# Fewer idle products at the head, an earlier first turn, QKV weights on another queue, and biases and rotary masks moved into idle time

### Which function is being tuned?

```python
# block 0: mod = silu(t_emb) @ ada_w + ada_b
x = x + gate_sa * self_attn(ln(x) * (1 + scale_sa) + shift_sa)       # 16 heads of 8
x = x + cross_attn(ln(x), context, key mask)
x = x + gate_ff * mlp(ln(x) * (1 + scale_ff) + shift_ff)             # gelu
# block 1: m = silu(mod) @ w_ada + b_ada, nine parts
h = ln(x) * (1 + sc_msa) + sh_msa
x = x + g_msa * (window_attn(h) @ w_so + b_so)      # windows of 64, rolled by 32
h = ln(x) * (1 + sc_mca) + sh_mca
x = x + g_mca * (topk_cross_attn(h, ctx, 16) @ w_co + b_co)
x = x + g_mlp * swiglu(ln(x) * (1 + sc_mlp) + sh_mlp)
# block 2: nine parts from cond @ adaLN_W
q, k = rope(h @ Wq), rope(h @ Wk)
x = x + g_msa * (attn(q, k, v, attn_mask) @ attn_out_W)
x = x + g_x * (cross_attn(...) @ co_W);  x = x + g_mlp * mlp(...)
# block 3: prototype attention, three experts with a softmax router, a sigmoid gate
return x + g * (routed @ out_w + out_b)
```

### What does the change do?

- Head: six idle products in place of ten; one in place of three between the condition products and the first transpose; two new ones after the transpose, ahead of the first projection. The QKV weights of block 0 (192 KB) are loaded by ScalarE's queue, behind x, instead of by SyncE's.
- The padding of the third value tile is written by GpSimd ahead of its first gates instead of by VectorE at the head. Where two condition columns are read, VectorE adds the bias and the one in one operation for each column.
- Window attention: two of five idle products and the one ahead of the output product go; the bias products stand behind the idle ones after the scores. The second half of the normalised output covers 96 columns instead of 128.
- Top attention: the bias products take the place of two idle ones ahead of the third transposes; the turn of the reciprocal sums stands behind most of the values.
- Rotary attention: the four products that open the score banks with the mask stand ahead of the projection, two of them ahead of the transpose, in place of three idle ones.

```diff
--- before.py
+++ after.py
@@ -181,7 +181,7 @@
         OT = sb("OT", [P, P])
         rsum = sb("rsum", [P, NCH, CH])
         ON = sb("ON", [P, P])
-        ONT = sb("ONT", [P, SHIFT + P])
+        ONT = sb("ONT", [P, P])
         sums = sb("sums", [P, CH, NCH])
         half_w = sb("half_w", [P, CH, WIN // 2])
         half_t = sb("half_t", [P, 2, 2, CH, 8])
@@ -247,7 +247,7 @@
             return {n: sem(n) for n in names}
 
 
-        ready = flags("silu", "zeros", "consts", "ident2", "centring", "x_init", "pads",
+        ready = flags("silu", "zeros", "consts", "ident2", "centring", "x_init", "pads", "pads2",
                       "row_zeros", "first_row", "masks", "rope_w", "x_copied",
                       "x_saved")
 
@@ -258,7 +258,7 @@
                      "fold_kept", "so0_kept", "co0_kept", "out1_kept", "out2_kept", "m2_0_kept", "m2_1_kept",
                      "m2_2_kept", "proto_kv_kept", "proto_w_kept", "values_kept", "e2o_a_kept", "e2o_b_kept",
                      "cols2_copied")
-        cols_sum = flags("cols_sum0", "cols_sum1", "cols_sum2", "cols_sum3")
+        cols_sum = flags("cols_sum1", "cols_sum2")
         gates_ready = [sem(f"gates_ready{l}") for l in range(3)]
 
         stats_done, aggr_done = sem("stats_done"), sem("aggr_done")
@@ -410,7 +410,6 @@
         def _(sp):
             sp.dma_start(FIRST[:, :], first).then_inc(loaded["first"], 16)
             sp.dma_start(W[0][:, 0:W0_QKV], w_dram[0][:, 0:W0_QKV]).then_inc(loaded["w0_ada"], 16)
-            sp.dma_start(W[0][:, W0_QKV:W0_MID], w_dram[0][:, W0_QKV:W0_MID]).then_inc(loaded["w0_qkv"], 16)
             sp.dma_start(W[0][:, W0_MID:W0_REST], w_dram[0][:, W0_MID:W0_REST]).then_inc(loaded["w0_mid"], 16)
             sp.dma_start(masks_u[:, :], masks).then_inc(loaded["masks"], 16)
             sp.dma_start(CT[:, :], ctx_t).then_inc(loaded["context"], 16)
@@ -438,6 +437,11 @@
                 pool.wait_ge(var_ready.sem, var_ready.count(p))
                 pool.tensor_tensor(rstd[:, :], var_eps[:, :], minus_half[:, :], ALU.pow).then_inc(rstd_done.sem, 1)
 
+            def value_pads2():
+                pool.memset(VC[2][:, :, :, HD + 1:], 0.0)
+                pool.memset(VC[2][:, :, 0, 0:HD + 1], 0.0)
+                pool.memset(VC[2][:, :, 1:, HD:HD + 1], 1.0).then_inc(ready["pads2"], 1)
+
             def centring():
                 pool.wait_ge(loaded["first"], 16)
                 pool.tensor_copy(ID2[:, :].rearrange("p (t q) -> p t q", t=2),
@@ -529,6 +533,7 @@
                     norm(p)
                 if p == 0:
                     centre_x()
+                    value_pads2()
                     gates(0)
                 if p == 2:
                     gates(1)
@@ -553,6 +558,7 @@
         @block.scalar
         def _(act):
             act.dma_start(X0[:, :], x).then_inc(loaded["x"], 16)
+            act.dma_start(W[0][:, W0_QKV:W0_MID], w_dram[0][:, W0_QKV:W0_MID]).then_inc(loaded["w0_qkv"], 16)
             act.wait_ge(ready["pads"], 1)
             act.activation(table_probe[:, 1:2], table_probe[:, 0:1], ACT.Silu)
             act.wait_ge(loaded["first"], 16)
@@ -689,6 +695,7 @@
                 act.wait_ge(made["kv2_made"], 1)
                 for j in range(CH):
                     act.activation(KMC[2][:, j, :], bank(BK, 0, NC), ACT.Copy, scale=heads[:, j:j + 1])
+                act.wait_ge(ready["pads2"], 1)
                 act.activation(VC[2][0:NC, :, 1:, 0:HD], bank(BK, P, 2 * P, NC).rearrange(
                     "p (c j d) -> p c j d", c=NCH, d=HD), ACT.Copy).then_inc(kept["kv2_kept"], 1)
                 act.activation(K3[:, :], bank(BK, 256, 256 + NC), ACT.Copy, scale=SCALE3)
@@ -876,7 +883,7 @@
                               stop=True).then_inc(made["proto_w_made"], 1)
                 if p == 6:
                     values_hidden(BSET, 3, NHB).then_inc(made["values_made"], 1)
-                    idle(2, BXT)
+                    open_masked(0, 2)
                 if p == 7:
                     m2_products(2, 0, BQ)
                     m2_products(2, 2, BSET).then_inc(made["m2_2_made"], 1)
@@ -1059,12 +1066,14 @@
                         pe.wait_ge(kept["cols0_kept"], 1)
                     open_scores(p)
                     pe.wait_ge(kept["m2_0_kept" if p == 1 else "m2_2_kept"], 2)
+                if p == 0:
+                    idle(2, 0)
                 if PHASES[p] == ROPE:
-                    idle(1, 0)
+                    open_masked(2, NCH)
                     pe.wait_ge(kept["values_kept"], 1)
                 project(p)
                 if PHASES[p] == ROPE:
-                    open_masked(p)
+                    open_masked_turned(p)
                 elif p == 1:
                     out_products(0, "co", BXT, 0).then_inc(made["co0_made"], 1)
                 else:
@@ -1108,13 +1117,16 @@
                     idle(3, BXT)
                 project_out(p)
 
-            def open_masked(p):
+            def open_masked(c0, c1):
 
                 pe.wait_ge(ready["masks"], 4)
-                for c in range(NCH):
+                for c in range(c0, c1):
                     pe.matmul(bank(c, 0, CH * P), ident_b[:, :],
                               self_mask_b[:, :].unsqueeze(1).broadcast_to([P, CH, P]), start=True, stop=False,
                               skip_group_check=True)
+
+            def open_masked_turned(p):
+
                 for c in (2, 1, 3):
                     if c == 2:
                         pe.wait_ge(rope_mult.sem, rope_mult.count(p, 1))
@@ -1133,7 +1145,8 @@
                 pe.wait_ge(kept["fold_kept"], 1)
                 idle(2, 0)
                 scores(p)
-                idle(5, BQ)
+                idle(3, BQ)
+                attention_biases(p)
                 pe.wait_ge(wexp_done.sem, wexp_done.count(p, 1))
                 transposes(p, 0)
                 idle(2, BK)
@@ -1156,8 +1169,6 @@
                 turn_over(p)
                 pe.wait_ge(pt_last_ready[1].sem, pt_last_ready[1].count(p))
                 values(p, 3, stop=True, j0=2)
-                attention_biases(p)
-                idle(1, BXT)
                 add_output(p)
 
             def top_attention(p):
@@ -1194,7 +1205,8 @@
                 pe.wait_ge(sel_ready.sem, sel_ready.count(p, 2))
                 transposes(p, 1)
                 idle(4, 1)
-                idle(5, 1)
+                attention_biases(p)
+                idle(3, 1)
                 pe.wait_ge(kept["e2o_a_kept"], 1)
                 pe.wait_ge(sel_last.sem, sel_last.count(p, 1))
                 transposes(p, 2)
@@ -1204,14 +1216,13 @@
                 last_transposes(p, 0)
                 pe.wait_ge(sel_last.sem, sel_last.count(p, 3))
                 last_transposes(p, 1)
-                turn_over(p)
                 pe.wait_ge(pt_ready[2].sem, pt_ready[2].count(p))
                 values(p, 2)
                 pe.wait_ge(pt_last_ready[0].sem, pt_last_ready[0].count(p))
                 values(p, 3, j1=2)
+                turn_over(p)
                 pe.wait_ge(pt_last_ready[1].sem, pt_last_ready[1].count(p))
                 values(p, 3, stop=True, j0=2)
-                attention_biases(p)
                 add_output(p)
 
             def mlp(p):
@@ -1293,12 +1304,12 @@
                     ins.then_inc(expert_done, 1)
 
             pe.wait_ge(ready["zeros"], 1)
-            idle(10, 0)
+            idle(6, 0)
             pe.wait_ge(loaded["first"], 16)
             pe.wait_ge(loaded["w0_ada"], 16)
             pe.wait_ge(ready["silu"], 1)
             cols(0, "ada", 0, 2, BSET).then_inc(made["ada0_made"], 1)
-            idle(3, BXT)
+            idle(1, 0)
             for p, kind in enumerate(PHASES):
                 weights_for(p)
                 if kind == PROTO:
@@ -1323,7 +1334,7 @@
             dve.memset(table_probe[:, 0:1], 0.0).then_inc(ready["pads"], 1)
 
             def value_pads():
-                for v in [V, *VC]:
+                for v in (V, VC[0], VC[1]):
                     dve.memset(v[:, :, :, HD + 1:], 0.0)
                     dve.memset(v[:, :, 0, 0:HD + 1], 0.0)
                     ins = dve.memset(v[:, :, 1:, HD:HD + 1], 0.0 if v is VC[1] else 1.0)
@@ -1352,8 +1363,13 @@
                     dve.tensor_tensor(dst, wide_cols(src, 4)[:, 2:4], vcol(l, name, 0, n),
                                       ALU.add).then_inc(kept["gates0_kept"], 1)
                     return
-                i = {"ada0": 0, "cols0": 3, "cols1": 1}[step]
-                done = cols_sum[f"cols_sum{i}"]
+                if n == 2:
+                    src = wide_cols(src, 2, src_at)
+                    dve.tensor_tensor(dst[:, 0:1], src[:, 0:1], vcol(l, name), ALU.add)
+                    dve.scalar_tensor_tensor(dst[:, 1:2], src[:, 1:2], 1.0, vcol(l, name, 1), ALU.add,
+                                             ALU.add).then_inc(kept[f"{step}_kept"], 1)
+                    return
+                done = cols_sum["cols_sum1"]
```

(3 more changed lines are left out.)

### What did one profiled run look like?

The page is one execution under the profiler, slowest core; times in us unless marked ns, Lnnn a source line. Parts: engine busy times, 40 slices in busy tenths (PEclk is TensorE's granted clock), DMA queues, the critical chain, the costliest instruction groups (busy, mean ns, idle before and its releaser), DMA issues.

```text
span 111.4 us, 2380 instructions; the slowest of 8 cores (110.2 to 111.4 us)
## 1 busy us (share of the span) xinstructions
PE 100.0 (90%) x895; PEld 72.9 (65%) x895; DVE 56.2 (50%) x247; ACT 58.8 (53%) x175; POOL 23.1 (21%) x61
## 2 busy tenths in 40 slices
PE   6979999999988989999889789898999899998980
PEld 2447987679884547559555559266755676796870
DVE  6516864463123794279999445254632343012372
ACT  5612813297355672426779445392814296458660
POOL 6700202000234060200996520110001000113000
PEclk9999999999999999999999999999999999999999
DMA  3799999995000000000000000000000000000000
GB/s 92 114 269 325 342 304 373 334 323 230 12 0 0 9 0 0 0 0 0 6 0 6 0 0 0 0 0 6 0 0 0 6 0 0 0 6 3 0 0 24
DMA packets 1884, 7.75 MB, mean 70 GB/s; under 512 B 464, under 2 KB 1232, under 8 KB 1488
## 3 DMA queue, kind: packets, MB, share of 16 engines
q1 hardware_dynamic: 1728, 7.53, 21.6%
q10 hardware_dynamic: 144, 0.07, 0.2%
HBM read 7.53 MB, written 0.07 MB: 68 GB/s over the span
## 4 chain that ended last, share of the span: by engine, by line
PE 56%; issue 14%; ACT 13%; POOL 8%; DVE 7%; ACTq 0%; POOLq 0%; DVEq 0%
PE PS L800 8%; PE PS L804 7%; PE PS L976 4%; POOL rstd L439 4%; PE PS L1227 3%; PE PS L1006 3%; ACT HT L584 3%; PE PS L955 3%; PE PS L817 3%; PE PS L1015 3%; ACT E L654 2%; DVE MX L1458 2%; PE PS L894 2%; PE PS L985 2%; ACT square L567 2%
## 5 line engine op out<-in xcount | busy, mean ns | idle before, releaser
L800 PE MATMUL PS<-zero_b 128*128 128x512 bf16 x68 | 21.4, 425 | 0.9 <-POOL zero_b L428 0.9
L439 POOL TENSOR_TENSOR rstd<-var_eps,minus_half 128x1 f32<-128x1 f32 x10 | 5.6, 558 | 52.0 <-ACT square L567 52.0
L1458 DVE TENSOR_REDUCE MX<-PS 128x4 f32<-128x512 f32 (+2 forms) x20 | 9.8, 545 | 6.3 <-PE PS L955 5.7
L800 PEld LDWEIGHTS PS<-zero_b 128*128 128x128 bf16 x68 | 7.4, 115 | 6.2 <-issue 3.3
L562 ACT ACT_TABLE_LOAD x8 | 10.3, 1283 | 0.1
L627 ACT ACTIVATE E<-PS,MX 128x128 f32<-128x128 f32 (+2 forms) x24 | 6.0, 342 | 7.5 <-DVE MX L1458 7.5
L976 PE MATMUL PS<-FIRST,MX 128*128 128x128 f32 (+1 forms) x48 | 7.1, 278 | 0.6 <-DVE MX L1458 0.5
L584 ACT ACTIVATE HT<-PS,AG 128x128 f32<-128x128 f32 x8 | 3.7, 458 | 5.9 <-PE PS L894 5.9
L985 PE MATMUL PS<-FIRST,E 128*77 128x128 f32 (+1 forms) x34 | 5.6, 280 | 1.0 <-POOL E L482 0.6
L572 ACT ACTIVATE XN<-PS,rstd 128x128 f32<-128x128 f32 x9 | 3.3, 368 | 6.0 <-POOL rstd L439 6.0
L976 PEld LDWEIGHTS PS<-FIRST,MX 128*128 128x128 f32 (+1 forms) x48 | 5.2, 141 | 1.6 <-DVE MX L1458 1.6
(11 more groups left out here) (289 smaller groups left out, 226.8 us busy)
## 6 DMA issues: line engine op xcount, KB each, us to landing
W<-in_w SPq DMA_DIRECT2D x1, 2052.5 KB, 22.2
W<-in_w SPq DMA_DIRECT2D x1, 1920.0 KB, 13.7
W<-in_w SPq DMA_DIRECT2D x1, 1600.0 KB, 17.2
W<-in_w SPq DMA_DIRECT2D x1, 768.0 KB, 8.2
W<-in_w SPq DMA_DIRECT2D x1, 320.0 KB, 5.9
W<-in_w SPq DMA_DIRECT2D x1, 192.0 KB, 5.3
W<-in_w SPq DMA_DIRECT2D x1, 128.0 KB, 3.4
TABLES<-in_tables SPq DMA_DIRECT2D x1, 128.0 KB, 13.9
```

The source lines that it names most:

```text
L439: pool.tensor_tensor(rstd[:, :], var_eps[:, :], minus_half[:, :], ALU.pow).then_inc(rstd_done.sem, 1)
L800: pe.matmul(bank(at, 0, 512), zero_b[:, :].broadcast_to([P, P]), zero_b[:, :].broadcast_to([P, 512]), start=True, stop=True)
L1458: dve.tensor_reduce(MX[:, c, :], bank(c, 0, CH * n).rearrange("p (h k) -> p h k", h=CH), AX.X, ALU.max, negate=True).then_inc(max_done.sem, 1)
```

### What were the times without the change?

| | us |
|---|---|
| median of 3 runs (lowest to highest) | 113.07 (113.02 to 113.17) |
| the profiled execution's own time | 113.22 |
| its span in the profile | 111.4 |
| TensorE busy, matmul | 100.0 (90% of the span) |
| VectorE busy | 56.2 (50%) |
| ScalarE busy | 58.8 (53%) |
| GpSimd busy | 23.1 (21%) |
| chain that ended last: TensorE / issue / ScalarE / GpSimd / VectorE | 56% / 14% / 13% / 8% / 7% |
| 68 idle products, busy | 21.4 |

### What did the forecast say?

TensorE was taken to bound the head, its products leading the chain of waits. Gains of 0.75 (head), 0.15 (window), 0.35 (top) and 0.4 us (rotary) sum to 1.65 us, giving 111.5 us, range 110.6 to 113.2 us.

### Faster or slower?

The kernel now needs 0.57% more time.

| | before | after |
|---|---|---|
| median of 20 runs, us | 113.06 (112.70 to 113.25) | 113.65 (113.14 to 114.62) |
| ratio | 1 | 1.0057, 95% interval 1.0042 to 1.0073 |
| profiled execution, span of the slowest core | 111.4 | 111.9 |
| spans of the eight cores | 110.2 to 111.4 | 109.0 to 111.9 |

One of the twenty runs of the change (121.36 us) and one of the ten with the later start further down (120.39 us), in which the cores of one die show a granted clock of 0.84 to 0.93, count in the medians and are left out of ranges and ratios.

What follows compares the result with a forecast made beforehand.

Steps and rivals of the forecast that it cites:

- the head was to gain 0.75 us: Head: fewer idle products let the transpose start 0.7 us earlier; 0.75 us gained if QKV weights land before 7.2 us.
- The rival: Head: gap in TensorE's work at 3.5 to 4.7 us delays its clock; first scores 1.9 us longer; chance of slower 0.13.
- The load term: Head: condition weights land between 4.6 and 5.0 us, as another load shares the engines; their products end 0 to 0.4 us earlier.
- The later stages: Behind the head: window attention gains 0.15 us, top attention 0.35 us, rotary attention 0.4 us.
- that gate: Rotary attention: with 0.86 us of masks ahead of the projection, the masked keys gate next, which leaves 0.4 us.

Runs made afterwards that it cites:

- the later start: Changed kernel with its six idle products held back until GpSimd's last constant is written, started at 2.7 us instead of 0.9 us: 112.87 us, ratio 0.9994.

### Why was the prediction wrong?

The prediction was 111.5 us; measured were 113.65 us, against 113.06 us before.

- **The step that failed: the head was to gain 0.75 us.** It reasoned that four idle products less would let the condition products end up to 0.4 us earlier, and that one idle product in place of three behind them would let the transpose of the first normalised x (the turn) start 0.7 us earlier. On the slowest core the condition products ended 0.45 us later instead (6.19 to 6.64 us), the turn started 0.19 us earlier (7.25 to 7.06 us), the projection 0.15 us later (7.98 to 8.13 us), the scores ended 0.93 us later (11.18 to 12.11 us) and the self attention 0.95 us later (17.86 to 18.81 us). It ended later on five cores of eight.
- **The main cause is TensorE's clock, held back by a new pause.** Six idle products end at 3.6 us, and the condition weights land between 4.1 and 5.4 us. Behind this pause of 0.5 to 1.8 us the clock reached 2.4 GHz only between 8.4 and 10.3 us on five cores, where all eight had it by 7.1 us before; on the other three it had come by 5.3 us in spite of the pause. Two cores of one execution of the changed kernel show the price: cores 4 and 2 began the condition products at 5.29 and 5.45 us, behind pauses of 1.66 and 1.82 us, the first at the full clock and the second not, and their self attention ended at 16.80 and 18.81 us. On the five cores the four condition products took up to 1.20 us instead of 0.60 to 1.06 us, pairs of projections up to 0.76 us instead of 0.49 us, the first scores up to 1.65 us instead of 1.15 us. With ten idle products and all else of the change kept the kernel took 112.08 us, 1.6 us less than the change and 1.1 us less than before. With the same six products held back so that they end where the weights land it took 112.87 us, so the pause costs, not the missing four products; that the second time is 0.8 us above the first goes with the later start. With six idle products in place of ten as the only edit to the kernel before, it took 115.61 us, and there the two cores with a pause of only 0.15 us ended 2.6 us or more ahead of the other six.
- **The two rates.** The Trainium skill, TensorE: Matmul & The Clock Gate, section "What's actually happening", says that the array's clock is gated on how busy the engine has lately been, and that half rate is its idle state. By that rule, the trace agrees: the 0.43 and 0.21 us of the same idle product are the two rates, and filling the pause brought the higher one forward.
- **The rival had been named, priced with luck and weighed wrongly.** The prediction put a delayed clock at 113.3 us and gave slower a chance of 0.13. The price was close (0.35 us low). Its head (1.9 us lost less 0.75 us gained, 1.15 us) agrees with the 1.1 us between the change and the same kernel with the head of before (113.65 and 112.55 us), but by luck: it had the first scores take 1.9 us longer, and on the slowest core they took 0.12 us longer (2.03 and 2.15 us). The time went before them: 0.33 us in the condition products (0.86 and 1.19 us on the chain), which were at the low clock before the change as well but now start behind a pause, and 0.66 us from the projection to the scores (1.17 and 1.83 us). The chance was not close. It was read from one core and not quite rightly: the clock was put between 7.25 and 8.7 us, but the three idle products that end at 7.25 us took 1.06 us together, 0.35 us each and not 0.42 us, so it had risen within them. On that core it rose by 7.1 us, on core 0 at about 4.4 us, so the moment varies by more than 2 us under the same program. With eight cores and the slowest as the metric, an effect that strikes five in eight, as in this one execution, is nearly sure to set the time. The runs of the change scatter from 113.14 to 114.62 us, those of before from 112.70 to 113.25 us, as one would expect of a maximum over such draws.
- **The load term was right in direction and wrong in size.** The prediction had the condition weights land between 4.6 and 5.0 us with a second queue in use. They landed between 4.1 and 5.4 us, up to 4.2 us from issue. The mean of the cores was 3.7 to 3.8 us from issue in the three profiled kernels with two queues and 2.9 to 3.4 us in the five with one, so the queue is worth about 0.5 us, and the 0.9 us between the kernel before and the change holds scatter as well. The Trainium skill, DMA: Bandwidth & Descriptors, section "Queues, rings and completion order", has each DMA engine take turns between the queues that have work, packet by packet; the later landing agrees with it. It is not the main cause: with six idle products and the second queue taken out the kernel took 114.26 us, no better than the change.
- **The later stages: right in sign, half in size.** Predicted were 0.15 us in window, 0.35 us in top and 0.4 us in rotary attention, together 0.9 us. On core 2 the two traces lie 0.94 us apart ahead of window attention, 0.87 us behind it (the squares, with which the next stage starts, at 44.87 and 45.74 us), 0.73 us behind top attention (64.38 and 65.11 us) and 0.46 us behind rotary attention (83.95 and 84.41 us): gains of 0.07, 0.14 and 0.27 us, together 0.48 us. And with the head of before put back the kernel took 112.55 us, 0.5 us less than before by the ratio of 0.9955.

The chain that ended last after the change shows why two of them were smaller (start us, us, what). In window and top attention:

```profile
44.80 0.19 DVE ONT L1571
44.99 0.18 DVE ONT L1572
45.21 0.50 PE PS L811 x2
...
62.80 0.72 PE PS L1013 x12
63.52 0.26 PE PS L1030
63.78 0.37 PE PS L1013 x4
64.24 0.30 DVE ONT L1569
64.59 0.50 PE PS L811 x2
```

The bias products are gone from the chain and VectorE's normalised output has taken their place. In window attention 0.86 us of products left, and the squares behind came only 0.07 us earlier, as the output product now waits for the end of L1572. In top attention the turn of the reciprocal sums (L1030) now waits behind twelve value products (0.72 us), which themselves wait for a copy that ends at 62.7 us: the sums lie ready at 63.26 us and the turn starts at 63.52 us, a wait of 0.26 us that the prediction does not name. In rotary attention the end of the masks uncovered VectorE's chain to the masked keys:

```profile
74.21 0.42 DVE rope_k L1461
74.63 0.38 DVE rope_q L1464
75.01 0.21 DVE k_roped L1467
75.24 0.59 DVE KM L1433
...
75.97 1.15 PE PS L962 x16
```

The prediction had named that gate. Before the change the masked keys were ready at 75.09 us and the scores started at 75.48 us, and the 0.4 us it forecast is that distance; after the change the scores still start 0.14 us behind the end of the keys, which leaves 0.25 us.

What stays open: why three cores had the full clock at once behind pauses of 1.2 to 1.7 us and sixteen did not, whether the 0.61 us pause behind the turn, seen with six idle products in the kernel before, delays the clock in the same way, and what the queue of the QKV weights is worth in the total.

### What carries over to other kernels?

Idle products at a head are not filler up to the first load but a bridge to the first real product: size them by the latest landing over all cores, and when the landing moves later, as it did here by about 0.5 us with a second queue, lengthen them. Read the head on every core, as the clock rose at another moment on each (about 4.4 to 7.1 us before the change) and the slowest core is the time; and before you take products away from a chain, find the wait that ends next behind them, as that sets what is gained.

### What did the runs show of the hardware that was not expected?

- The full clock can be lost soon again: with six idle products in place of ten as the only edit to the kernel before, core 7 had it at 4.83 us. TensorE then waited 1.68 us for a load, and the granted clock stood at 0.74 from 6 to 8 us, at 0.50 from 8 to 12 us and at 0.56 from 12 to 14 us, though TensorE was busy throughout from 8 us on. With the head of before and the later parts of the change, a wait of 1.82 us for the same load on core 1 left the following products at full rate, so such a wait does not always lose it:

```profile
8.26 0.46 PE L911 MATMUL PS<-HT,W 128*128 128x128 f32 x2 [1.82 <-DMA W<-in_w]
```

- The granted clock of the profile shows that loss (0.50) but reads 1.00 in the head, where an idle product takes 0.43 us against 0.21 us later. At this kernel's start the clock is to be read from the durations of like products.
